# A fused adaLN, selective-scan and mixture-of-experts block: the front cut into 128-token units and partly moved into the first scan walk, the convolution on TensorE, and the routing moved into the last feed-forward steps

## What was changed

- The front works in units of 128 tokens (one tile of each batch). Five units come ahead of the walks, two more while the first chunk's step sizes are made, and nine of the 16 inside the first scan walk, one every second slot. A unit's modulation reads its factors from PSUM, so that normalising and modulating are two DVE operations a tile; the inverse roots are powers on POOL in place of ScalarE square roots with DVE reciprocals.
- Input, modulation weights and small parameters are loaded in parts, and part of them from the ScalarE queue.
- The convolution is three matmuls with diagonal weights on PE in place of three DVE operations.
- All gated rows are added on POOL (four units ahead of the walks, four in each of the first three walks); the last state of a scan tile is kept by ScalarE in place of POOL; the scan's output has three buffers in place of two.
- Shared weights are loaded and split inside the first walk (8 pieces), and the 48 expert pieces in the walks after it (16 each), in place of 24, 12 and 12 in the first three.
- In the end steps the last eight tiles are transposed and routed early, in steps 4 to 7; the routing is spread over steps 8 to 13; the row gathers start behind it, and the experts' first steps are issued together with end steps 14 and 15. Rows are scaled by their score ahead of their store, and the scaled rows and the residual rows are gathered apart.

```diff
+LEAD_U = 5
+WALK_U = 7
 PROJ = {1 + 3 * k: k for k in range(U // 2)}
...
         def piece(c, j):
 
             if c == 0:
-                return j
-            if c in (1, 2) and j % 2 == 1:
-                return NTILE + (c - 1) * NTILE // 2 + j // 2
+                return j // 3 if j % 3 == 2 else None
+            if j % 3 != 2:
+                return SHARED + (c - 1) * 2 * U + j // 3 * 2 + j % 3
             return None
...
+        def unit_of(j, after):
+
+            i, r = divmod(j - after, 2)
+            i += WALK_U
+            return i if r == 0 and WALK_U <= i < NU else None
...
+            def unit_root(i):
+
+                gp.wait_ge(S["rv2"], i + 1)
+                q = i % 4 * B
+                nc.gpsimd.tensor_tensor(rs[:, 1, q:q + B], rs[:, 1, q:q + B], expo[:, 0:B], ALU.pow).then_inc(S["sq2"], 1)
+
+            def unit_gated(i):
+
+                gp.wait_ge(S["h1"], B * (i + 1))
+                for b, t in enumerate(tiles(i)):
+                    ch.inc(nc.gpsimd.tensor_tensor(tmp[:, b, :], H[:, t, :], MODA[:, b, GA, :], ALU.mult))
+                for b, t in enumerate(tiles(i)):
+                    ch.wait(ch.n - B + 1 + b)
+                    nc.gpsimd.tensor_tensor(R[:, t, :], R[:, t, :], tmp[:, b, :], ALU.add).then_inc(S["r0"], 1)
+                gp.wait_ge(S["r0"], B * (i + 1))
...
-                if reused(c, i):
-                    gp.wait_ge(S["y"], c * NTILE + i - 1)
-                nc.gpsimd.tensor_tensor(g[:, i % 2, :], hs[:, i % 2, :], cs[:, k % NCS, :], ALU.mult) \
-                    .then_inc(S["g"], 1)
-                nc.gpsimd.tensor_copy(state[:, i:i + 1], hs[:, i % 2, CH - 1:CH]).then_inc(S["st"], 1)
+                if k >= 2:
+                    gp.wait_ge(S["y"], k - 1)
+                nc.gpsimd.tensor_tensor(g[:, k % 2, :], hs[:, k % NH, :], cs[:, k % NCS, :], ALU.mult).then_inc(S["g"], 1)
...
+            def unit_z(i):
+
+                act.wait_ge(S["nm2"], i + 1)
+                if i >= 2:
+                    act.wait_ge(S["zt"], i - 1)
+                for b, t in enumerate(tiles(i)):
+                    q = i % 4 * B + b
+                    nc.scalar.activation(z[:, i % 2, b, :], H[:, t, :], ACT.Identity, bias=nm[:, 1, q:q + 1],
+                                         scale=rs[:, 1, q:q + 1]).then_inc(S["z1"], 1)
...
+            def keep_state(k):
+                if k >= 0:
+                    act.wait_ge(S["sc"], k + 1)
+                    nc.scalar.activation(state[:, k % NTILE:k % NTILE + 1], hs[:, k % NH, CH - 1:CH], ACT.Copy).then_inc(S["st"], 1)
...
+            def unit_h(i):
+
+                if i == 0:
+                    v.wait_ge(S["sq1"], 1)
+                if i == LEAD_U:
+                    v.wait_ge(S["sq1"], 2)
                 n0 = ch.n
-                for u in range(U):
-                    v.wait_ge(S["n1"], c * U + u + 1)
-                    ch.inc(V.tensor_tensor(Ht(c, u), Ht(c, u), MODA[:, u // TPC, CA, :], ALU.mult))
-                for u in range(U):
-                    ch.wait(n0 + u + 1)
-                    V.tensor_tensor(Ht(c, u), Ht(c, u), MODA[:, u // TPC, SA, :], ALU.add).then_inc(S["h1"], 1)
-
...
+                    ch.inc(V.scalar_tensor_tensor(H[:, t, :], R[:, t, :], mvx[:, B * i + b, 0:1], PS[:, mod_bank(b), D:2 * D],
+                                                  ALU.subtract, ALU.mult))
+                for b, t in enumerate(tiles(i)):
+                    ch.wait(n0 + b + 1)
+                    V.scalar_tensor_tensor(H[:, t, :], H[:, t, :], rsx[:, B * i + b:B * i + b + 1], PS[:, mod_bank(b), 0:D],
+                                           ALU.mult, ALU.add).then_inc(S["h1"], 1)
+                q = i % 4 * B
+                n0 = ch.n
+                for b, t in enumerate(tiles(i)):
+                    v.wait_ge(S["h1"], B * i + b + 1)
+                    ch.inc(V.bn_stats(st[:, q + b, :], H[:, t, :]))
+                for b in range(B):
+                    ch.wait(n0 + b + 1)
+                    ch.inc(V.bn_aggr(mv[:, 1, q + b, :], st[:, q + b, :]))
                 ch.wait()
-                aggregate(1, "rv2")
-
...
+            def unit_nm(i):
+                v.wait_ge(S["sq2"], i + 1)
+                q = i % 4 * B
+                V.scalar_tensor_tensor(nm[:, 1, q:q + B], mv[:, 1, q:q + B, 0], -1.0, rs[:, 1, q:q + B], ALU.mult, ALU.mult) \
+                    .then_inc(S["nm2"], 1)
...
-            def pro_slot(c, n, j):
-                if j in (CONV, CONV + 1):
-
-                    X = j - CONV
-                    ch.link(V.tensor_scalar(cv[:, X, :], XIN[:, X, bass.ds(n * CH, CH)], par[:, X, 0:1], None, ALU.mult))
-                    ch.link(V.scalar_tensor_tensor(cv[:, X, :], XIN[:, X, bass.ds(n * CH + 1, CH)], par[:, X, 1:2],
-                                                   cv[:, X, :], ALU.mult, ALU.add))
-                    V.scalar_tensor_tensor(cv[:, X, :], XIN[:, X, bass.ds(n * CH + 2, CH)], par[:, X, 2:3],
-                                           cv[:, X, :], ALU.mult, ALU.add).then_inc(S["cv"], 1)
...
-                v.wait_ge(S["bb"], c * NTILE + i + 1)
+                k = c * NTILE + i
+                v.wait_ge(S["bb"], k + 1)
                 ch.link(V.tensor_tensor(PS[:, i % 2, :], ww(c, X), PS[:, i % 2, :], ALU.mult))
-                v.wait_ge(S["da"], c * NTILE + i + 1)
-                if reused(c, i):
-                    v.wait_ge(S["g"], c * NTILE + i - 1)
-                    v.wait_ge(S["st"], c * NTILE + i - 1)
-                V.tensor_tensor_scan(hs[:, i % 2, :], dA[:, i % 2, :], PS[:, i % 2, :], state[:, i:i + 1],
+                v.wait_ge(S["da"], k + 1)
+                if k >= NH:
+                    v.wait_ge(S["g"], k - NH + 1)
+                    v.wait_ge(S["st"], k - NH + 1)
+                if c >= 1:
+                    v.wait_ge(S["st"], k - NTILE + 1)
+                V.tensor_tensor_scan(hs[:, k % NH, :], dA[:, k % 2, :], PS[:, i % 2, :], state[:, i:i + 1],
                                      ALU.mult, ALU.add).then_inc(S["sc"], 1)
...
-                if isinstance(c, int) and c == 0 and j < U * (NC - NC // 2):
-
-                    late, u = NC // 2 + j // U, j % U
-                    ch.link(V.tensor_tensor(yb[:, j % 2, :], Ht(late, u), MODA[:, u // TPC, GA, :], ALU.mult))
-                    V.tensor_tensor(Rt(late, u), Rt(late, u), yb[:, j % 2, :], ALU.add).then_inc(S["r0l"], 1)
+                if c == 0:
+                    if (i := unit_of(j, 0)) is not None:
+                        unit_h(i)
+                    if (i := unit_of(j, 1)) is not None:
+                        unit_nm(i)
...
+            def one_hot():
+                v.wait_ge(S["lgc"], Q3)
+                v.wait_ge(S["lg8"], U)
...
+            def routing(s):
+                if s == 8:
+                    one_hot()
+                elif s == 9:
+                    running_counts()
+                    expert_ends()
+                elif s == 10:
+                    places()
+                    one_hot_rows(0)
+                elif s == 11:
+                    one_hot_rows(1)
+                elif s == 12:
+                    one_hot_tiles(0)
+                    one_hot_tiles(1)
+                elif s == 13:
+                    row_ids()
...
+            def unit_t(i):
+
+                pe.wait_ge(S["z1"], B * (i + 1))
+                pe.wait_ge(S["zev"], i)
+                for b in range(B):
                     for k in range(KD):
-                        last = T.matmul(PS[:, 7, X:X + 1], winT[:, m, k, :], lnbc[:, k:k + 1],
-                                        start=(j == 0), stop=(j == n - 1))
-                        j += 1
-            last.then_inc(S["w0"], 1)
-            pe.wait_ge(S["m1"], 1)
...
+            def unit_in(i):
+
+                pe.wait_ge(S["zev"], i + 1)
+                if i >= 1:
+                    pe.wait_ge(S["xev"], 2 * i)
                 for X, ops in ((0, ((0, 0), (1, 1))), (1, ((2, 1),))):
                     j, n = 0, len(ops) * KD
                     for m, b in ops:
                         for k in range(KD):
-                            last = T.matmul(PS[:, 4 + X, :], winT[:, m, k, :], zT[:, b, k, :],
+                            last = T.matmul(PS[:, 7, X * P:(X + 1) * P], winT[:, m, k, :], zT[:, i % 2, b, k, :],
                                             start=(j == 0), stop=(j == n - 1))
                             j += 1
                 last.then_inc(S["xin"], 1)
 
-            with pe.Fori(0, NC - 1) as c:
...
+            def conv(n, X, bank):
+                pe.wait_ge(S["xev"], 2 * min(4 * n + 5, NU))
+                for k in range(3):
+                    last = T.matmul(PS[:, bank, :], dg[:, k, X, :], XIN[:, X, n * CH + k:n * CH + k + CH],
+                                    start=(k == 0), stop=(k == 2))
+                last.then_inc(S["cvp"], 1)
...
+            unit_t(0)
+            pe.wait_ge(S["m1"], 1)
+            unit_in(0)
+            unit_t(1)
```

(222 more changed lines are left out.)

1120 lines of the change are left out of this document (581 added, 539 removed), and 6 rows, old and new, of the table names.

## The program it belongs to

```python
# x: (2, 2048, 256); c: (2, 256); eight experts, one per token
mod = (silu(c) @ wmod).reshape(2, 6, 1, 256)
sa, ca, ga, sb, cb, gb = (mod[:, i] for i in range(6))       # ga, gb: magnitude at least 0.25
h = layernorm(x) * (1 + ca) + sa
x = x + ga * attn(h)
h = layernorm(x) * (1 + cb) + sb
x = x + gb * ffn(h)

def attn(h):                                   # 96 channels, 16 states
    u = layer_norm(h, ln_w, ln_b) @ in_proj_W.T
    u = silu(conv1d(u, conv_w, padding=1) + conv_b)          # 3 taps, depthwise
    delta_r, Bp, Cp = split(u @ x_proj_W.T, (6, 16, 16))
    delta = softplus(delta_r @ dt_proj_W.T + dt_proj_b) * 0.001
    state = exp(delta * A) * state + delta * Bp * u          # a scan over 2048 tokens
    y = (state * Cp).sum(states) + u * D_param
    return y @ out_proj_W.T + h

def ffn(x):
    logits = x @ router_w.T
    e, s = argmax(logits), sigmoid(max(logits))
    routed = expert_e(x * s)                                 # up * silu(gate), then down
    shared = silu(x @ sgW) * (x @ suW) @ sdW
    return shared + routed
```

## Where the time went without the edit

| | us |
|---|---|
| median of 3 runs (lowest, highest) | 850.12 (847.92, 852.56) |
| the profiled execution, its own time | 852.16 |
| span of its trace | 850.3 |
| busy: PE, DVE, ACT, POOL | 613.4, 618.7, 352.7, 360.3 |
| mean granted TensorE clock | 0.852 of full speed |

### One profiled run, no edit

One profiled execution on the slowest core, in us unless ns is written; L12 is line 12 of the kernel. 1 busy time (PEld: TensorE's weight loads), 2 busy tenths in 40 slices (PEclk: granted clock), 3 DMA queues, 4 the chain that ended last, 5 costly groups with the idle time before them and its releaser, 6 DMA issues.

```text
span 850.3 us, 11070 instructions
## 1 busy us (share of the span) xinstructions
PE 613.4 (72%) x3040; PEld 336.6 (40%) x3040; DVE 618.7 (73%) x1179; ACT 352.7 (41%) x616; POOL 360.3 (42%) x426
## 2 busy tenths in 40 slices
PE   0634666056756876699768988889952999999993
PEld 0232322011212322355334554466631666666662
DVE  5578931899999879877798987776565566666663
ACT  0325734644454563544553433334311444444430
POOL 0006510057767765656565545513103244444421
PEclk9957768567556966989988999999985999999997
DMA  9300002246756553344436223395312132323310
GB/s 293 81 1 1 0 1 73 79 137 197 224 185 179 180 185 115 99 134 130 136 100 191 82 68 102 98 403 211 101 51 69 56 92 85 88 72 88 92 46 8
DMA packets 56860, 96.38 MB, mean 113 GB/s; under 512 B 11448, under 2 KB 28611, under 8 KB 55684
## 3 DMA queue, kind: packets, MB, share of 16 engines
q1 hardware_dynamic: 51812, 81.18, 30.0%
q0 software_dynamic: 4992, 14.51, 5.8%
HBM read 70.16 MB, written 26.41 MB: 114 GB/s over the span
## 4 chain that ended last, share of the span: by engine, by line
PE 35%; DVE 10%; issue 3%; DMA 1%; ACT 1%; DVEq 0%; POOL 0%; POOLq 0%; ACTq 0%
PE PS L1435 9%; PE PS L1436 9%; PE PS L1437 9%; PE PS L1442 3%; DVE WR L1033 3%; PE PS L1429 2%; DVE PS L1028 2%; PE PS L1385 2%; DVE av L1088 1%; DMA out<-yb,idout 1%; PE PS L1376 0%; DMA H<-xs,idin 0%; PE PS L1411 0%; PE PS L1410 0%; DVE WSh L1236 0%
## 5 line engine op out<-in xcount | busy, mean ns | idle before, releaser
L550 POOL TENSOR_TENSOR WR<-WR 128x512 f32<-128x512 f32 x96 | 127.5, 1328 | 160.6 <-DVE WR L1033 160.6
L1033 DVE TENSOR_TENSOR_SCAN WR<-WR,PS 128x512 f32<-128x512 f32 x96 | 122.9, 1280 | 5.8 <-ACT WR L715 1.4
L1385 PE MATMUL PS<-WR,CST 128*128 128x512 f32 x192 | 121.0, 716 | 0.1
L1376 PE MATMUL PS<-WR 96*128 96x512 bf16 x96 | 43.1, 451 | 98.0 <-DVE WR L1033 97.8
L715 ACT ACTIVATE WR<-H,WR 128x512 f32<-128x512 f32 x96 | 68.4, 718 | 66.9 <-DVE WR L1033 61.1
L602 POOL DMA_INDIRECT out<-yb,idout x39 | 39.5, 1012 | 102.9 <-DVE yb L1283 83.8
L1270 DVE TENSOR_TENSOR av<-sg,PS 128x512 f32<-128x512 f32 x39 | 26.8, 688 | 66.2 <-ACT sg L826 66.2
L1376 PEld LDWEIGHTS PS<-WR 96*128 96x128 bf16 x96 | 9.6, 101 | 150.4 <-DVE WR L1033 140.8
L1028 DVE TENSOR_TENSOR PS<-H,PS 128x512 f32<-128x512 f32 x96 | 65.8, 685 | 0.1
L572 POOL TENSOR_TENSOR WR<-WR 128x512 bf16<-128x512 f32 x48 | 53.9, 1123 | 20.8 <-ACT WR L769 20.7
L592 POOL DMA_INDIRECT H<-xs,idin x39 | 38.5, 986 | 56.5 <-DVEq L1249 44.9
(11 more groups left out here) (234 smaller groups left out, 1462.4 us busy)
## 6 DMA issues: line engine op xcount, KB each, us to landing
WR<-crows SPq DMA_DIRECT2D x64, 192.0 KB, 3.4
wsp<-WR SPq DMA_DIRECT2D x48, 256.0 KB, 2.1
WR<-wsp SPq DMA_DIRECT2D x8, 1536.0 KB, 12.9
WR<-in_L_ffn_gate_up_proj SPq DMA_DIRECT2D x32, 256.0 KB, 3.3
WR<-crows SPq DMA_DIRECT2D x64, 128.0 KB, 3.2
xs<-R SPq DMA_DIRECT2D x8, 520.0 KB, 4.3
R<-in_L_attn_feat_patch SPq DMA_DIRECT2D x2, 2048.0 KB, 11.0
WR<-crows SPq DMA_DIRECT2D x64, 64.0 KB, 3.6
```

The source lines that it names most:

```text
L550: nc.gpsimd.tensor_tensor(g[:, i % 2, :], hs[:, i % 2, :], cs[:, k % NCS, :], ALU.mult) \
L1033: V.tensor_tensor_scan(hs[:, i % 2, :], dA[:, i % 2, :], PS[:, i % 2, :], state[:, i:i + 1], ALU.mult, ALU.add).then_inc(S["sc"], 1)
L1376: T.matmul(PS[:, i % 2, :], sel[0:SR, i, :], parts(c, SR), start=True, stop=True) \
L1385: T.matmul(PS[:, 3, :], ident, g[:, i % 2, :], start=(i in (0, NA)), stop=(i in (NA - 1, NTILE - 1))).then_inc(S["y"], 1)
```

## Forecast, written ahead of the run

The front was taken as bound by chains between engines, the first walk by DVE, with PE busy 5 of 29 us in the routing. 850 - 50 - 20 - 17 = 763 us; predicted 765, 8 in 10 between 735 and 800.

## Timing with the edit

New time over old: 0.9138, so faster.

The changed kernel took 776.95 us, the median of four runs (775.86 to 779.57), beside 851.34 us for the kernel before on the same chip (847.92 to 853.40): a ratio of 0.9138, 95% interval 0.9103 to 0.9174, or 74 us. The profiled execution, the longest of the four, has a span of 777.7 us, 72.6 us under that of before.

A forecast was written before the change was run, and what follows sets the result against it.

The forecast's parts named there:

- 50 us off the front: Stage up to the first scan: bound by chains between engines, first scan to start near 112 us, 50 us less.
- 20 off the walks: The four scan walks: first walk 8 us shorter, the three later ones 12 us shorter together.
- 17 off the end: Behind the walks: 29 us routing spread over end steps, lengthening them by some 8, gather's 3.7 us partly open; 17 us off.
- the rest of the lead: Front: first matmuls, convolution, projections and softplus around seven units (5.5 us each, 39 us), put at 70 us.
- 8 us shorter forecast: First walk, taken as DVE-bound: 29 us of gated rows leave DVE, 30 us of units come in; 8 us shorter.
- a window: First walk's length before the change, taken as 120 us with DVE busy 115.6.
- 12 us shorter forecast: Three later walks, freed of convolution and some POOL and buffer waits, with more weight pieces: 12 us shorter together.
- The way to the other side: First walk: nine unit rounds and f32 convolutions at low clock stretch it over 90 us; about 858 us; slower 0.05.

## Afterwards

### Why the prediction was right, and where it missed

The prediction was 765 us, between 735 and 800; 777 was measured. Its sum was 50 us off the front, 20 off the walks and 17 off the end. The scans in the traces show 54, 2 and 17: two stages came out as forecast, and the walks, 18 us off, are most of what separates the sum from the result. The main cause of the gain is that work which stood alone, with most engines waiting, now lies inside stages whose engines still had time: putting the nine units back ahead of the walks costs 15.5 us, putting the load and split of the shared weights back ahead of them costs 18.5, and putting the routing back behind the end steps costs 19.9. Each was tried alone and is uncertain by some 3 us. Together they are 54 of the 74 us if they add (40 by the spans of the profiled executions, 13.5, 12.9 and 13.8); the rest was not isolated.

**The front (50 us forecast, 53.9 found).** Of the 53.9, 3.7 are the stage's end, which the prediction took at 163 us, where the first scan came at 166.7. That the front was bound by waits and not by an engine, and that the first scan would start near 112 us, held: it starts at 112.8. With all units ahead it starts at 140.7, with the shared weights' split ahead at 130.7, which is 27.9 and 17.9 us later; if the two add, some 8 of the 53.9 are left for the rest of the reorganised front. One of the waits was not between engines: DVE waited 17.9 us for the load of the shared weights. Inside the sum the terms are off and cancel, so that the hit at 112 is in part luck. A unit was put at 5.5 us; two that follow each other directly in the front start 3.6 us apart, and nine more cost 27.9, 3.1 each. At 3.6 seven make 25 us and not 39, and the rest of the lead, put at 70 with no row behind it, is some 88. And 39 and 70 make 109, not the 112 stated.

**The first walk (8 us shorter forecast, 1.6 found).** The step that failed first is a window: the prediction took 120 us from 163 to 283 us for the first walk, and that stretch holds 30 scans, where a walk has 24; the walk took 95.1 us. That 29 us of gated rows leave DVE and some 30 us of units come in was right: DVE's work went from 92.7 to 85.0 us, and the units are 28 us of it. What failed with it is that the walk would follow DVE's work: 7.7 us less of it shortened the walk by 1.6, and without any unit, at 57 us of DVE work, it still took 79.2. What holds it there was not isolated.

**The later walks (12 us shorter forecast, 0.5 found).** This is the term that was mis-sized most. The convolution's move from DVE to PE was counted here as a saving of DVE, and its load on PE in the first walk alone, where the second walk carries one too. The third walk did fall by 7.4 us (112.3 to 104.9), and rises by 5.1 with the last two chunks' convolutions back on DVE. The second rose by 8.8 (86.4 to 95.2), nearly all of it in its last eight slots (36.3 to 44.2 us), where the convolution of the chunk after the next now runs on PE and ScalarE waits 14.4 us in its order for it and for PE's work ahead of it; with the convolution back on DVE these slots take 39.4. That is 4.8 of the 7.9 us; the other 3 were not isolated, and with the logarithms issued ahead of the convolution's output the slots take 42.2 and the whole 776.1 us, no different; with the shared weights' split ahead of the walks they take 41.6, at a granted clock of 0.84 in place of 0.79, and why is open. In the first 16 slots of that walk POOL's gated rows cost 3 to 5 us (45.7 us without them, 49.0 to 51.0 in runs with them), so that these slots are no shorter than before the change (50.1 us). The weight pieces, which the prediction named too, were not tried alone.

**The end (17 us forecast, 16.6 found).** Routing of 29 us, in which PE was busy 5, was to lie under the end steps, lengthen them by 8 and leave a part of the gather open. The gather was issued 91.5 us behind the last scan, where the end steps had ended 81 us behind it before: 10 us longer, as DVE fills the steps that hold the routing (4.96 of 5 us, with PE at 2.61 and a granted clock of 0.63). With the routing behind them the end steps end 82 us behind the last scan again, so the routing is what lengthens them. The gather's 3.00 us stays open almost whole (PE waits 2.98 of it), where a part was forecast; the first rows are there 13.2 us sooner. The other 3.4 us lie in the experts' stage. With the routing put behind the end steps the stretch from the last scan on takes 303.7 us, against 304.5 before the change.

**The way to the other side** did not come: it needed nine unit rounds and f32 convolutions at a low TensorE clock to stretch the first walk by more than 90 us. The granted clock in that walk rose from 0.61 to 0.91, while PE's work in it grew from 56.2 of 95.1 us to 69.8 of 93.5, and the nine units lengthen it by 14.3.

### To carry to other kernels

Work that stands alone ahead of or behind a long pipelined stage is worth moving into it even where the stage's busiest engine must do it: here nine units with 28 us of DVE work cost 28 us in the front and 14 in the first walk, whose DVE is busy 72% of the time without them. An operation that moves to another engine is a saving where it was and a load where it goes, at a particular slot; price both, and look at which engine waits, in its own order, for its result. And cut the stages of a trace at events of the program (here the scans) before any sum rests on their lengths.

### What was not expected of the hardware

POOL's power for the inverse roots is costly by the column: 0.70 us for 2 columns, 1.65 for 8 and 1.98 for 10, some 0.16 us for each further column, (1.98 - 0.70) / 8. One of 22 columns took 5.28 us in the front, where that slope gives 3.9; it started 0.17 us behind a DVE cast of 1.75 us, at 71.36 us, in this profile. Whether the cast held it was not tried.

```profile
L546 POOL TENSOR_TENSOR WR<-WR,expo 128x22 f32<-128x22 f32 x1 | 5.3, 5279 | 26.7 <-DVE WR L990 26.7
L521 POOL TENSOR_TENSOR rs<-rs,expo 128x2 f32<-128x2 f32 x7 | 4.9, 700 | 35.3 <-DVE rs L1017 35.3
...
13.43 1.98 POOL L546 TENSOR_TENSOR WR<-WR,expo 128x10 f32<-128x10 f32 x1 [13.00 <-DVE WR L990]
71.36 1.75 DVE L1132 CAST WR<-WR 96x3072 bf16<-96x3072 f32 x1
...
L589 POOL TENSOR_TENSOR rs<-rs,expo x3: 1646/1647/1652, 250.2 to 453.7; 128x8 f32<-128x8 f32 x3
```

DVE's operations with two inputs in SBUF were stretched beside a busy POOL. In the first walk of the kernel before, the multiplication of the gated rows (L1105, 128x256) took 0.40 us where it started ahead of POOL's operation and 1.28 where POOL's had started first; the addition (L1106) started behind one of POOL, took 1.37 us and ended 0.3 behind it. In the mean of 16 it took 1,318 ns, where an addition with an input in PSUM took 405:

```profile
206.97 0.40 DVE L1105 TENSOR_TENSOR yb<-H,WR 128x256 f32<-128x256 f32 x1
207.41 1.37 DVE L1106 TENSOR_TENSOR R<-R,yb 128x256 f32<-128x256 f32 x1
210.62 1.28 DVE L1105 TENSOR_TENSOR yb<-H,WR 128x256 f32<-128x256 f32 x1
...
207.14 1.36 POOL L550 TENSOR_TENSOR WR<-WR 128x512 f32<-128x512 f32 x1 [0.91 <-DVE WR L1033]
210.52 1.09 POOL L572 TENSOR_TENSOR WR<-WR 128x512 bf16<-128x512 f32 x1 [1.70 <-ACT WR L769]
```

The units' operations, with one input in PSUM, kept 466 and 476 ns inside the walk. The Trainium skill, "SBUF — State Buffer", section "SBUF: two separate sides", says that DVE and GpSimd share one pair of ports under an exclusive lock, which the one that starts first holds for its whole instruction, and that DVE operations with two SBUF inputs come under it against GpSimd operations that read SBUF; these rows agree.
